# A two-layer decoder on eight cores: the maxima split through the upper half of fp32, triangle and mask matmuls merged per bank, and a new table for the planner

## The chip, the cores and the metric

One Trainium2 chip, all eight NeuronCores. Each core computes one of the eight examples of the batch and never speaks to another. The metric is the device time of the slowest core in microseconds.

## The reference

The model has two layers on x, an array (8, 512, 256), with a second input ctx of the same shape. Every stage is added to x, and its input is a layer norm of x:

```
x = x + attn0(norm(x))            # 16 heads of 16, rotary, causal
x = x + cross0(ctx, norm(x))      # q from norm(x), k and v from ctx
x = x + gated_ffn(norm(x))        # silu(x Wg) * (x Wu), then Wd; integer weights / 127
x = x + attn1(norm(x))            # causal, with a linear bias per head and distance
x = x + cross1(norm(x), ctx)      # masked keys; softmax(...) * group_prob, then v
x = x + ternary_ffn(norm(x))      # activations rounded to 8 bits, weights to -1, 0, 1; gelu
```

In each attention, softmax runs over 512 keys:

```
att = where(mask, q @ k.T / 4, -inf);  att = softmax(att);  y = att @ v
```

## The kernel before, in words

**Units.** The 512 rows of an example are cut in two halves of 256. Six stages times two halves make twelve units, numbered 0 to 11: units 0 and 1 are the rotary attention, 2 and 3 the first cross-attention, 4 and 5 the gated network, 6 and 7 the attention with the linear bias, 8 and 9 the weighted cross-attention, 10 and 11 the ternary network. Units of different stages overlap, as the first half of a stage needs the second half of the one before only for its keys.

**An attention unit.** `project` makes q and k in fp32, `take` copies them out of PSUM, and `cast1`, `part1`, `cast2`, `part2` split them into three bf16 parts, which SyncE moves by DMA into stacked rows `qs` and `ks` (`stack n x part`: three, two and one transfers), so that one bf16 matmul over 98 rows yields fp32 logits. `slopes` are two more rows of it. There is one buffer `parts_q` and one `parts_k` for all units, so the `cast1` of the next unit waits until the three stacks of the unit before have landed.

Softmax needs each query's maximum first. Per group of four heads, `search` computes the logits with queries on the partitions (chunks of at most one PSUM bank of 512 columns: four heads of 128 keys, two of 256, or one), `max` reduces them on VectorE, and `neg` splits the negated maxima of the group (128 x 8 values) into three bf16 parts. `turn_neg` transposes these on TensorE, `take_neg` copies them on ScalarE to `mrows`, and `max_rows` moves them by DMA into three more rows of `qs`. Then `scores` computes the logits a second time, keys on the partitions, less the maximum, into one of two banks `e` (two heads of 256 queries in each), `exp` takes the exponential on ScalarE into `probs`, and `values` multiplies by v into `acc`. `save`, `gather`, `norm_o`, `turn_o`, `take_o`, `out` and `add` finish the unit.

A causal unit adds a large negative triangle to its logits by a further matmul of the constants `diag` and `tri` (L1244 in the search, L1271 in the scores). The weighted attention adds the key mask by a matmul of `diag_mask` and `maskT` (L1273), and multiplies the exponentials by `group_prob` on VectorE and GpSimd (`weigh_v`, `weigh_p`, L780); in three groups of four ScalarE also sums the exponentials of the search (`total`).

**Order.** Nothing is ordered by hand. `Plan` lists all operations with an engine, a cost in ns, and what they depend on, and schedules them once: of the operations of an engine that could start within `PATIENCE` of the earliest, it takes the one with the highest rank less `EAGER` times its start. The rank is the longest path behind an operation plus a shift in ns from the table `HURRY`, by stage and unit. The result is one list for each engine, which that engine then executes strictly in order, waiting on a semaphore where a dependence is not yet met. The five PSUM banks `bank0` to `bank4` are also given out by the plan. So the order is set by numbers alone: costs, `PATIENCE`, `EAGER`, `HURRY`.

## Time and profile before

| | |
|---|---|
| median of 3 runs | 408.86 us (408.18 to 409.71) |
| profiled execution | 405.27 us |
| its span, slowest core (of 399.3 to 403.5) | 403.5 us |
| TensorE busy | 338.0 us, 84% |
| VectorE busy | 293.7 us, 73% |
| ScalarE busy | 226.3 us, 56% |
| GpSimd busy | 97.7 us, 24% |
| share of the chain that ended last | TensorE 49%, VectorE 20%, DMA 14% |
| first search starts | 38.7 us |
| last exponential of unit 9 ends | 367.6 us |

The span is from the first to the last instruction of the core. The table's busy times count an engine's instructions; an engine can be idle because it waits for another or for a transfer, and only such gaps on the engine that sets the pace at that place cost time. The cores run independently, and their spans lie within 4.2 us of each other.

### The profile page before, as it was taken

What the parts mean: (1) busy time and instruction counts of PE and PEld (TensorE: products, weight loads), DVE (VectorE), ACT (ScalarE), POOL (GpSimd) and SP (SyncE); (2) the same over time, 40 slices, a digit from 0 to 9 for tenths busy, and PEclk for the clock granted to TensorE, in tenths of its full rate; (3) what the DMA queues carried; (4) which work ended last, traced back from release to release, by engine and by line L of the source; (5) the groups of instructions that cost most, each with busy time, mean ns of one, the idle gap of its engine ahead of it and who ended that gap; (6) DMA issues with size and microseconds to landing.
All of it is one profiled execution on the core that took longest, in us unless ns stands there. A gap on an engine that the chain in (4) does not pass through costs nothing.

```text
span 403.5 us, 7612 instructions; the slowest of 8 cores (399.3 to 403.5 us)
## 1 busy us (share of the span) xinstructions
PE 338.0 (84%) x2786; PEld 207.2 (51%) x2786; DVE 293.7 (73%) x702; ACT 226.3 (56%) x494; POOL 97.7 (24%) x94
## 2 busy tenths in 40 slices
PE   1941798799998999989995899899999889888573
PEld 0731655365454434468884664555555434444343
DVE  3583936574798797342343899999989999986695
ACT  1231153566556868654330383477989779974443
POOL 1462130230020000102422200200263655567000
PEclk9995889899999999999999999999999999999859
DMA  6469999776024100346799573060004100000001
GB/s 164 109 88 143 156 145 205 84 105 81 4 93 95 27 3 2 94 102 98 81 119 205 111 84 34 2 81 1 5 2 62 19 2 4 1 2 0 2 0 52
DMA packets 33384, 26.90 MB, mean 67 GB/s; under 512 B 3882, under 2 KB 31786, under 8 KB 33322
## 3 DMA queue, kind: packets, MB, share of 16 engines
q1 hardware_dynamic: 30964, 23.81, 37.1%
q0 software_dynamic: 2384, 2.62, 4.1%
q8 instruction: 22, 0.36, 0.4%
q14 instruction: 14, 0.11, 0.1%
HBM read 14.95 MB, written 0.52 MB: 38 GB/s over the span
## 4 chain that ended last, share of the span: by engine, by line
PE 49%; DVE 20%; DMA 14%; issue 5%; ACT 5%; SPq 3%; POOL 3%; POOLq 0%; ACTq 0%; DVEq 0%
PE e L1268 9%; PE bank L1241 8%; PE acc L1306 7%; DMA ks<-parts_k 6%; DVE mx L1008 5%; DVE bank L1005 4%; PE bank L1208 4%; PE bank L1324 3%; SPq L627 3%; PE acc L1304 3%; PE bank L1337 2%; DMA qs<-in_slopes 2%; DMA qs<-mrows 2%; ACT probs L846 2%; DMA ident<-in_ident 2%
## 5 line engine op out<-in xcount | busy, mean ns | idle before, releaser
L846 ACT ACTIVATE probs<-e 128x512 f32<-128x512 f32 x224 | 117.8, 565 | 40.0 <-PE e L1268 19.6
L1008 DVE TENSOR_REDUCE mx<-bank 128x1 f32<-128x512 f32 (+3 forms) x152 | 91.1, 655 | 18.7 <-PE bank L1244 14.4
L1268 PE MATMUL e<-qs,ks 101*128 101x256 bf16 x448 | 88.6, 267 | 7.4 <-ACT probs L846 5.4
L1241 PE MATMUL bank<-ks,qs 98*128 98x512 bf16 (+3 forms) x256 | 73.9, 354 | 21.8 <-DMA qs<-in_slopes 13.9
L1268 PEld LDWEIGHTS e<-qs,ks 101*128 101x128 bf16 x448 | 39.6, 98 | 45.9 <-ACT probs L846 22.6
L780 POOL TENSOR_TENSOR wprobs<-probs,gT 128x512 f32<-128x512 f32 x32 | 46.6, 1466 | 59.7 <-ACT probs L846 31.1
L1241 PEld LDWEIGHTS bank<-ks,qs 98*128 98x128 bf16 x256 | 25.4, 102 | 49.1 <-issue 25.2
L1306 PE MATMUL acc<-probs,v 128*32 128x256 f32 (+1 forms) x640 | 48.5, 374 | 0.7 <-ACT probs L846 0.7
L1005 DVE CUSTOM_DVE_ANT_0 bank<-bank,mneg 128x512 f32<-128x512 f32 x64 | 42.7, 715 | 1.6 <-PE bank L1241 1.3
L730 POOL TENSOR_SCALAR veps<-mv 128x2 f32<-128x2 f32 x12 | 2.6, 217 | 140.5 <-DVE mv L939 140.5
L856 ACT ACTIVATE bank<-bank,mx 128x512 f32<-128x512 f32 x48 | 31.3, 655 | 0.5 <-DVE mx L1005 0.4
L1273 PE MATMUL e<-maskT,mats 128*128 128x256 bf16 x128 | 30.9, 273 | 0.0
L780 DVE TENSOR_TENSOR wprobs<-probs,gT 128x512 f32<-128x512 f32 x32 | 25.4, 811 | 3.8 <-PE acc L1304 1.8
L1244 PE MATMUL bank<-mats 128*128 128x128 bf16 x128 | 26.9, 239 | 0.0
L1208 PE MATMUL bank<-xnT,weights 128*128 128x256 f32 x96 | 25.3, 416 | 1.8 <-ACT xnT L794 1.8
L836 ACT ACTIVATE mrows<-bank 12x256 bf16<-12x256 bf16 x32 | 11.7, 365 | 19.4 <-PE bank L1251 19.2
L1208 PEld LDWEIGHTS bank<-xnT,weights 128*128 128x128 f32 x96 | 19.4, 209 | 5.8 <-issue 1.3
L1271 PE MATMUL e<-mats 128*128 128x128 bf16 x128 | 22.0, 220 | 0.0
L1304 PE MATMUL acc<-wprobs,v 128*32 128x256 f32 x256 | 20.4, 388 | 1.4 <-DVE wprobs L780 1.2
L1306 PEld LDWEIGHTS acc<-probs,v 128*32 128x32 f32 x640 | 12.8, 108 | 16.2 <-issue 12.9
L828 ACT ACTIVATE parts_k<-f_k 128x512 bf16<-128x512 f32 x16 | 10.1, 630 | 18.6 <-DMA ks<-parts_k 13.2
L752 POOL TENSOR_TENSOR f_k<-f_k,parts_k 128x512 f32<-128x512 f32 x8 | 9.3, 1164 | 43.2 <-ACT parts_k L828 43.2
(124 smaller groups left out, 524.1 us busy)
## 6 DMA issues: line engine op xcount, KB each, us to landing
qs<-parts_q SPq DMA_DIRECT2D x48, 128.0 KB, 4.5
ks<-parts_k SPq DMA_DIRECT2D x48, 128.0 KB, 6.0
weights<-in_w_attn SPq DMA_DIRECT2D x8, 512.0 KB, 5.7
ffn_area<-in_w SPq DMA_DIRECT2D x2, 1024.0 KB, 8.0
bias_row<-in_b_attn SPq DMA_DIRECT2D x4, 256.0 KB, 7.3
gT<-in_gT SPq DMA_DIRECT2D x1, 1024.0 KB, 6.5
ffn_area<-in_w_down POOLq DMA_DIRECT2D x1, 768.0 KB, 13.6
x<-in_x SPq DMA_DIRECT2D x2, 256.0 KB, 5.7
```

Source lines behind the costliest of these rows:

```text
L780: ops.tensor_tensor(self.wprobs[:, u % 2, heads, :], self.probs[:, u % PROBS, heads, :], self.gT[:, kt:kt + 1, self.columns(n)].broadcast_ ...
L846: nc.scalar.activation(self.probs[:, u % PROBS, 2 * i:2 * i + 2, q0:], self.e[(2 * u + i) % E_BANKS][:, :, q0:], ACT.Exp, scale=ISCALE).th ...
L856: nc.scalar.activation(bank[:], bank[:], ACT.Exp, bias=least, scale=-1.0, accum_out=self.total[:, half_of(n), g, qt, h:h + 1]).then_inc(do ...
L1005: ins = nc.vector.tensor_tensor_reduce(bank[:], bank[:], self.mneg[:, TH * half_of(n) + qt, :], -ISCALE, HIGHEST, ALU.add, ALU.min, out)
L1008: ins = nc.vector.tensor_reduce(out, bank[:, 0:keys * len(heads)].rearrange("p (h c) -> p h c", c=keys), AX.X, ALU.max)
L1208: ins = mm(bank[:, o * HALF:(o + 1) * HALF], self.weights[:, slot, m, f, o * P:(o + 1) * P], src[:, f, :], start=f == 0, stop=f == F - 1)
L1241: ins = mm(out, self.qs[0:K_SEARCH, half_of(n), h, qt * P:(qt + 1) * P], self.ks[0:K_SEARCH, attention_of(n) % 2, h, 0:keys], start=True, ...
L1244: ins = mm(out[:, keys - P:], self.diag, self.tri_qk, start=False, stop=True)
L1268: ins = mm(out[:, q0:], self.ks[0:K_ALL, attention_of(n) % 2, h, kt * P:(kt + 1) * P], self.qs[0:K_ALL, half_of(n), h, q0:], start=True, s ...
L1273: ins = mm(out, self.diag_mask, self.maskT[:, kt, self.columns(n)], start=False, stop=True)
L1304: ins = mm(out, vh, self.wprobs[:, u % 2, hh, :], start=first and not summed, stop=last, tile_position=at)
L1306: ins = mm(out, vh, self.probs[:, u % PROBS, hh, q0:], start=first, stop=last, tile_position=at)
```

## The change

Three things change in the code. The maxima are kept in fp32 as `top`, unscaled. The upper 16 bits of an fp32 number are themselves a bf16 number, its truncation; so `high` is a view of the same memory as bf16 with step 2, and the split is two subtractions, each rest written behind the number it came from. The three parts are then read by `turn_neg` straight from that view. The factor -1, or 4 in the weighted attention, is applied by `take_neg`, in a copy that was there.

The triangle and mask matmuls of a bank are merged: one matmul whose moving operand repeats the same 128 or 256 columns with step 0 for each head, and whose output covers all heads in the bank. For this, only the first matmul of a bank starts it (`start=k == 0`).

And the planner's numbers are new: the costs of what changed, `PATIENCE`, `EAGER`, and the whole table.

```
-    PATIENCE = {"act": 100, "dve": 150, "pool": 50, "pe": 0, "sp": 150}
-    EAGER = 2.0
+    PATIENCE = {"act": 0, "dve": 250, "pool": 150, "pe": 0, "sp": 250}
+    EAGER = 5.0
...
-              **{("search", n): v for n, v in {0: 160100, 1: -900, 2: -78600, 7: 115800, 8: 5200, 9: -1300}.items()},
+              **{("search", n): v for n, v in {0: -127800, 2: -46100, 6: -200, 7: -900, 8: 2500, 9: 1200}.items()},
...
-            op(("neg", n, g), "dve", 690, ...
+            op(("neg", n, g), "dve", 275, ...
...
+    def high(self, b):
+
+        return self.top[:, b].bitcast(BF16).rearrange("p t a (h w) -> p t a h w", w=2)[:, :, :, :, 1]
...
-                mx, mr, mp = self.mx[:, b], self.mr[:, b], self.mp[:, b]
-                scale = 1.0 / ISCALE if is_weighted(n) else -1.0
-                nc.vector.tensor_scalar(mp[:, :, 0, :], mx, scale, None, ALU.mult).then_inc(chain, 1)
+                top, high = self.top[:, b], self.high(b)
+                nc.vector.tensor_tensor(top[:, :, 1, :], top[:, :, 0, :], high[:, :, 0, :], ALU.subtract).then_inc(chain, 1)
                 dve.wait_ge(chain, next(count))
-                nc.vector.scalar_tensor_tensor(out=mr, in0=mx, scalar=scale, in1=mp[:, :, 0, :],
-                                                                     op0=ALU.mult, op1=ALU.subtract).then_inc(chain, 1)
-                dve.wait_ge(chain, next(count))
-                nc.vector.tensor_copy(mp[:, :, 1, :], mr).then_inc(chain, 1)
-                dve.wait_ge(chain, next(count))
-                nc.vector.tensor_tensor(mp[:, :, 2, :], mr, mp[:, :, 1, :], ALU.subtract).then_inc(done, 1)
+                nc.vector.tensor_tensor(top[:, :, 2, :], top[:, :, 1, :], high[:, :, 1, :], ALU.subtract).then_inc(done, 1)
...
                 for k, hh in enumerate(heads):
                     h = HG * g + hh
-                    out = bank[:, k * keys:(k + 1) * keys]
-                    ins = mm(out, ..., start=True, stop=not is_causal(n))
-                    if is_causal(n):
-                        ins = mm(out[:, keys - P:], self.diag, self.tri_qk, start=False, stop=True)
+                    ins = mm(bank[:, k * keys:(k + 1) * keys], ..., start=k == 0, stop=not is_causal(n), ...)
+                if is_causal(n):
+                    corner = bank[:, 0:keys * len(heads)].rearrange("p (h c) -> p h c", c=keys)[:, :, keys - P:]
+                    ins = mm(corner, self.diag, self.tri_qk[:, None, :].broadcast_to([P, len(heads), P]), start=False, stop=True, ...)
...
-                    if on_diagonal(n, kt):
-                        ins = mm(out[:, q0:q0 + P], self.diag, self.tri_kq, start=False, stop=True)
-                    if is_weighted(n):
-                        ins = mm(out, self.diag_mask, self.maskT[:, kt, self.columns(n)], start=False, stop=True)
+                if on_diagonal(n, kt):
+                    ins = mm(e[:, :, q0:q0 + P], self.diag, self.tri_kq[:, None, :].broadcast_to([P, 2, P]), start=False, stop=True, ...)
+                if is_weighted(n):
+                    ins = mm(e[:], self.diag_mask, self.maskT[:, kt:kt + 1, self.columns(n)].broadcast_to([P, 2, HALF]), ...)
```

What the new table moves is best seen in the engines' lists. The rows below give the line, the operation, output and inputs, and the shape; line numbers of the changed kernel are two or three off.

GpSimd, in the first operations of unit 0, right after the reciprocal roots of the norm; `turned` is the product with the sine for the rotary embedding (`rope_sin`, q and then k), `x<-x,bias_row` is `residual`, `f_k` and `parts_k` the split of k. Before:

```order
L746 TENSOR_TENSOR turned<-turned,rope 128x512
L739 TENSOR_TENSOR x<-x,bias_row 128x512
L746 TENSOR_TENSOR turned<-turned,rope 128x512
L739 TENSOR_TENSOR x<-x,bias_row 128x512
L752 TENSOR_TENSOR f_k<-f_k,parts_k 128x512
```

Of the change:

```order
L748 TENSOR_TENSOR turned<-turned,rope 128x512 x2
L741 TENSOR_TENSOR x<-x,bias_row 128x512 x2
L754 TENSOR_TENSOR f_k<-f_k,parts_k 128x512
```

Both residuals now stand behind both sines. On VectorE at the same place (L968 is `rope_add`, L961 and L962 `rope_turn`, L975 `part1` and `part2` of q, L983 `take_v`), before:

```order
L968 TENSOR_TENSOR f_q<-f_q,turned 128x512
L961 STREAM_SHUFFLE turned<-f_k 128x512
L962 TENSOR_TENSOR f_k<-f_k,rope 128x512
L975 TENSOR_TENSOR f_q<-f_q,parts_q 128x512
L975 TENSOR_TENSOR parts_q<-f_q,parts_q 128x512
L983 TENSOR_TENSOR v<-bank,bias_row 128x32x16
L968 TENSOR_TENSOR f_k<-f_k,turned 128x512
```

Of the change:

```order
L971 TENSOR_TENSOR f_q<-f_q,turned 128x512
L964 STREAM_SHUFFLE turned<-f_k 128x512
L965 TENSOR_TENSOR f_k<-f_k,rope 128x512
L978 TENSOR_TENSOR f_q<-f_q,parts_q 128x512
L971 TENSOR_TENSOR f_k<-f_k,turned 128x512
L978 TENSOR_TENSOR parts_q<-f_q,parts_q 128x512
L986 TENSOR_TENSOR v<-bank,bias_row 128x32x16
```

`rope_add` of k has passed `part2` of q and `take_v`. The second place is ScalarE at the end of unit 0's exponentials (`probs<-e`; 128x512 is key tile 0, 128x2x128 key tile 1; the first row is `take_neg 1 0`). `parts_k<-f_k` is `cast1` or `cast2` of the next units' keys. Before:

```order
L836 ACTIVATE mrows<-bank 12x256
L846 ACTIVATE probs<-e 128x512
L828 ACTIVATE parts_k<-f_k 128x512
L846 ACTIVATE probs<-e 128x512
L866 ACTIVATE o_sum<-acc 128x256
L846 ACTIVATE probs<-e 128x2x128 x2
L828 ACTIVATE parts_k<-f_k 128x512
L866 ACTIVATE o_sum<-acc 128x256
L846 ACTIVATE probs<-e 128x512 x2
```

Of the change:

```order
L838 ACTIVATE mrows<-bank 12x256
L849 ACTIVATE probs<-e 128x512 x2
L869 ACTIVATE o_sum<-acc 128x256
L809 ACTIVATE f_k<-bank,bias_col 128x256 x2
L849 ACTIVATE probs<-e 128x2x128 x2
L869 ACTIVATE o_sum<-acc 128x256
L830 ACTIVATE parts_k<-f_k 128x512
L849 ACTIVATE probs<-e 128x512 x2
```

`cast1 3 k` stood between the two exponentials of the last group's key tile 0 and now stands behind the last `save` of unit 0. `take 3 k` (`f_k<-bank`) has moved back too. The third place is the end of TensorE's list: the last products of unit 9 (`acc<-wprobs,v`), and behind them `gather` (`o_sum`), `turn_o` (`o_norm`), `out` (`weights,oT`), and the ternary network (`xq`, `w,xqT`). Before:

```order
L1304 MATMUL acc<-wprobs,v 32x256 x4
L1324 MATMUL bank<-weights,oT 128x256 x4
L1304 MATMUL acc<-wprobs,v 32x256 x4
L1312 MATMUL bank<-ident,o_sum 128x128 x2
L1304 MATMUL acc<-wprobs,v 32x256 x4
L1312 MATMUL bank<-ident,o_sum 128x128 x2
L1318 MATMUL bank<-ident,o_norm 128x128 x4
L1324 MATMUL bank<-weights,oT 128x256 x4
L1356 MATMUL bank<-mats,xq 128x128 x4
```

Of the change:

```order
L1310 MATMUL bank<-ident,o_sum 128x128 x4
L1302 MATMUL acc<-wprobs,v 32x256 x8
L1310 MATMUL bank<-ident,o_sum 128x128 x2
L1354 MATMUL bank<-mats,xq 128x128 x4
L1316 MATMUL bank<-ident,o_norm 128x128 x4
L1362 MATMUL bank<-w,xqT 128x512 x4
L1322 MATMUL bank<-weights,oT 128x256 x4
L1362 MATMUL bank<-w,xqT 128x512 x4
```

`out 8` no longer stands among the last products, and the first hidden block of unit 10 now stands ahead of `out 9`. On VectorE the matching moves are `add 8`, `stats 10`, `norm 10` and `xmax 10`, now among the last `weigh_v`, and the first `hround`, now ahead of `norm 11`.

In the list of SyncE, `max_rows 6 1` stood behind the six stack transfers of unit 7's keys and now stands behind the six of unit 7's queries. On TensorE, `turn_x 5` stood ahead of `down 4` and now stands behind it, and `project_v 2` has moved from unit 0's weights stage into unit 1's.

## Rows read from the trace of the kernel before

**Rows 1.** The page: TensorE's busy time, its and the DMA engines' 40 slices

```profile
PE 338.0 (84%) x2786; PEld 207.2 (51%) x2786; DVE 293.7 (73%) x702; ACT 226.3 (56%) x494; POOL 97.7 (24%) x94
...
PE   1941798799998999989995899899999889888573
...
DMA  6469999776024100346799573060004100000001
```

**Rows 2.** Windows: stretch, length, busy of each engine, granted clock, DMA share, GB/s

```profile
80.00:160.00 80.00, 77.77 (x693) 39.74 (x686) 64.94 (x155) 53.27 (x113) 5.95 (x8) 1.00 0.29 52
...
260.00:300.00 40.00, 39.82 (x391) 22.20 (x391) 37.01 (x102) 31.80 (x79) 7.58 (x7) 1.00 0.16 22
300.00:360.00 60.00, 52.90 (x479) 27.76 (x479) 56.42 (x140) 51.98 (x130) 31.53 (x24) 1.00 0.11 15
```

**Rows 3.** Waits of TensorE, 300 to 372 us: us in total, times, longest

```profile
PE bank L1251 <- DVE mp L1029: 3.9, 4, 1.3
```

**Rows 4.** Tile `mp` on VectorE: ns min/median/max, first and last start

```profile
L1022 DVE TENSOR_SCALAR mp<-mx x32: 165/172/1104, 41.8 to 355.8; 128x8 bf16<-128x8 f32 x32
L1024 DVE SCALAR_TENSOR_TENSOR mr<-mx,mp x32: 166/168/1251, 42.3 to 356.0; 128x8 f32<-128x8 f32 x32
L1027 DVE CAST mp<-mr x32: 171/172/1285, 42.5 to 357.3; 128x8 bf16<-128x8 f32 x32
L1029 DVE TENSOR_TENSOR mp<-mr,mp x32: 166/168/169, 42.7 to 357.5; 128x8 bf16<-128x8 f32 x32
```

**Rows 5.** Timeline around 77 us: start, duration, engine, instruction

```profile
77.03 0.17 DVE L1027 CAST mp<-mr 128x8 bf16<-128x8 f32 x1
...
77.24 0.17 DVE L1029 TENSOR_TENSOR mp<-mr,mp 128x8 bf16<-128x8 f32 x1
```

**Rows 6.** Timeline of TensorE, unit 0's diagonal and unit 9's mask

```profile
54.19 0.22 PE L1271 MATMUL e<-mats 128*128 128x128 bf16 x1
54.25 0.27 PE L1268 MATMUL e<-qs,ks 101*128 101x256 bf16 x1
...
331.52 0.27 PE L1273 MATMUL e<-maskT,mats 128*128 128x256 bf16 x1
331.63 0.27 PE L1268 MATMUL e<-qs,ks 101*128 101x256 bf16 x1
```

**Rows 7.** Timeline, 17 to 28 us; the idle time before in brackets

```profile
17.03 1.26 POOL L739 TENSOR_TENSOR x<-x,bias_row 128x512 f32<-128x512 f32 x1
17.17 1.67 DVE L968 TENSOR_TENSOR f_q<-f_q,turned 128x512 f32<-128x512 f32 x1 [1.23 <-POOL turned L746]
...
22.65 0.98 DVE L975 TENSOR_TENSOR parts_q<-f_q,parts_q 128x512 bf16<-128x512 f32 x1 [0.69 <-ACT parts_q L828]
...
24.15 0.67 DVE L968 TENSOR_TENSOR f_k<-f_k,turned 128x512 f32<-128x512 f32 x1
...
25.52 1.87 SPq L627 DMA_DIRECT2D ks<-parts_k  x3
```

**Rows 8.** The chain that ended last: start, us, what

```profile
31.29 7.33 DMA qs<-in_slopes
```

**Rows 9.** Timeline of ScalarE and TensorE, 71 to 73 us

```profile
71.78 0.63 ACT L828 ACTIVATE parts_k<-f_k 128x512 bf16<-128x512 f32 x1 [4.43 <-DMA ks<-parts_k]
...
72.95 0.23 PE L1268 MATMUL e<-qs,ks 101*128 101x128 bf16 x1 [4.20 <-ACT probs L846]
```

**Rows 10.** Timeline of TensorE, unit 6's first search

```profile
219.74 0.22 PE L1241 MATMUL bank<-ks,qs 98*128 98x128 bf16 x1 [4.48 <-DMA ks<-parts_k]
```

**Rows 11.** Timeline of SyncE's queue and TensorE, unit 6

```profile
231.56 5.75 SPq L627 DMA_DIRECT2D qs<-mrows  x3
...
237.53 0.28 PE L1268 MATMUL e<-qs,ks 101*128 101x256 bf16 x1
```

**Rows 12.** The chain that ended last, `out 8`

```profile
367.52 1.92 PE bank L1324 x8
```

**Rows 13.** Timeline of VectorE, `norm 11`

```profile
380.31 0.73 DVE L948 TENSOR_SCALAR xn<-x,mv,rstd 128x256 f32<-128x256 f32 x2 [1.13 <-POOL rstd L732]
```

More of the change, by code:

```diff
@@ L265, in attention @@
                 other = ("rope_add", n - 1 if x == "q" else n, "k" if x == "q" else "q")
-                op(("rope_turn", n, x), "dve", 1300, [("take", n, x), ("load_rope", half), other if other[1] >= 0 else None])
-                op(("rope_sin", n, x), "pool", pool(512), [("rope_turn", n, x)])
+                op(("rope_turn", n, x), "dve", 1300, [("take", n, x), ("load_rope", half), other if other[1] >= 0 else None], late=-550)
+                op(("rope_sin", n, x), "pool", 1550, [("rope_turn", n, x)])
                 op(("rope_add", n, x), "dve", dve(512), [("rope_sin", n, x)])
@@ L298, in attention @@
                     op(("total", n, g, i), "act", 662, [("max", n, g, i)])
-            op(("neg", n, g), "dve", 690, [("max", n, g, i) for i in range(len(chunks))] + ([("turn_neg", *old)] if old else []))
+            op(("neg", n, g), "dve", 275, [("max", n, g, i) for i in range(len(chunks))] + ([("turn_neg", *old)] if old else []))
             op(("turn_neg", n, g), "pe", 209, [("neg", n, g)], drain=("take_neg", n, g))
@@ L852, in act_program @@
                 bank = self.bank_of(*op)
-                least = self.mx[:, no % 4, qt, h:h + 1]
+                least = self.top[:, no % 4, qt, 0, h:h + 1]
                 if self.unmet(act, "max", n, g, i):
```

47 lines of the change are left out of this document (25 added, 22 removed).

## The prediction, made before the changed kernel ran

> **What bounds the kernel now.** I read the page first, for each engine's share and its slices in time. TensorE is busy for 338.0 us of a span of 403.5 us, and its slices stand at 9 almost everywhere after the first fifth [rows 1]. So the question at each place is whether TensorE has a gap that the change can close. The busy time by stretch answers it: from 80 to 160 us TensorE is busy for 77.77 of 80 us and from 260 to 300 us for 39.82 of 40, so nothing but less TensorE work helps there; from 300 to 360 us, the weighted attention, it is busy for 52.90 of 60 and VectorE for 56.42 of 60, so VectorE sets the pace [rows 2]. The waits of TensorE in the last stage of attention say which VectorE work it is: four times `turn_neg` waited for the last instruction of `neg`, 3.9 us in all [rows 3]. That leaves the gaps ahead of 80 us, one gap of 4.48 us ahead of unit 6's first search [rows 10] and the tail.
>
> **The maxima split.** In unit 0, `neg` is four instructions of 168 to 172 ns by the medians [rows 4]; about 0.03 us lies between two (start at 77.03, 0.17 long, the next at 77.24) [rows 5], so one costs 4 x 0.17 + 3 x 0.03 = 0.79 us. The changed one is two subtractions like the last of the four, 2 x 0.17 + 0.03 = 0.38 us: 0.41 us saved, 32 times, 13 us of VectorE work. Most of it is not on the path, as TensorE covers it from 80 to 160 and from 260 to 300 us. In the weighted stage it is. There the first three instructions are also held up, to 1.10, 1.25 and 1.29 us at worst, while the subtraction never took over 169 ns in 32 executions [rows 4]. The 3.9 us of waits [rows 3] are the ceiling; a `neg` that is 0.4 us shorter without a hold-up takes at least 4 x 0.41 = 1.6 us from them. I take 3.0, nearer the top, because two of the three kinds of instruction that are held up are gone. The range for it is 0 (the next wait, for the exponentials, stands as late) to 3.9.
>
> The Trainium skill speaks against the end of that step: Advanced Engine Details and Errata, VectorE Performance Modes, says that the second SBUF port of VectorE is shared with GpSimd and that the two block each other, and VectorE: DVE Perf Modes ("Two Vector instructions with no wait between them") has an operation with two SBUF tensors read through that shared interface, which both new subtractions do. By the row the old subtraction of the same kind was not held up once. By the page the hold-ups would stay, and the term would be 1.6 instead of 3.0.
>
> The unscaled split moves the factor -1 (or 4, in the weighted attention) into `take_neg`, which was a copy on ScalarE already: no instruction more, cost 0. `turn_neg` loads 12 columns with a step of two values in place of one; I take 0, as the load lies ahead of a 128-column pass.
>
> **The merged matmuls.** The instruction counts fall by 40 in the searches of the first halves, 64 on the diagonal of the scores and 64 for the mask, 168 in all. But starts of neighbours show what each cost: 0.06 us for 128 columns (54.19 to 54.25) and 0.11 for 256 (331.52 to 331.63), in a row of others [rows 6]. Two passes of 128 columns take the time of one of 256, and the weight loads already lie under the passes. What can be saved is the rounding, a few ns each: under 0.5 us, taken as 0. Below nothing: a moving operand that repeats itself with step 0 is not in this trace; see the rivals.
>
> The Trainium skill (TensorEngine Tiling (Array Packing), Instruction Overhead) gives each matmul about 60 cycles of overhead. By that page the merge would give back 168 x 25 ns = 4.2 us of TensorE time; by the row it gives nearly nothing, and the sum goes by the row.
>
> **The order, at the start.** Only the first transfers matter here. Before, GpSimd's `residual 0` ran at 17.03 under VectorE's `rope_add` of q, which took 1.67 us, and `rope_add` of k stood behind `part2` and `take_v`, at 24.15; the next transfers of k could then be issued at 25.52, and SyncE issued without a break up to the slopes [rows 7], issued at 31.29, whose landing, 7.33 us later, starts the first search [rows 8]. Now `residual 0` stands behind both sines, and `rope_add` of k ahead of `part2`. The first saves up to 1.67 - 0.67 = 1.0 us (0.67 is what the same addition took at 24.15 with nothing beside it); the second the two instructions it passes, 0.98 us and one as long as the addition, 0.67 [rows 7]. Sum 2.5 us, low end 0 if the transfers, which fill the DMA engines from about 27 us on, land no earlier [rows 1]. The three maxima splits ahead of the third `turn_neg` are on the path, as VectorE paces the start of unit 0: 3 x 0.41 = 1.2 us.
>
> **The order, at 68 to 73 us.** TensorE stands still for 4.20 us ahead of 72.95, for an exponential; ScalarE had not reached it, as the cast of unit 3's keys ahead of it waited 4.43 us for the transfer of unit 2's [rows 9]. Now that cast stands behind the last exponentials of unit 0, and TensorE has in front of the next exponential it needs the rest of unit 0, nine searches and `turn_o`, about 5.9 us of work; but it also arrives some 5.5 us earlier (1.9 us of it because `project_v 2` moved behind). And the casts of unit 2's keys themselves moved back by some exponentials, so the transfer is issued no earlier. So the gap doesn't vanish. It ends with the landing; I leave 2.0 us of it and take 2.2, with 0 and 4.2 as ends. Behind it comes the full stretch up to 160 us, which neither adds nor takes.
>
> **Unit 6.** `turn_x 5` (0.6 us) is no longer ahead of `down 4`, on which the chain to the stacked keys and the gap of 4.48 us hang [rows 10]: 0.6, low end 0. Against it: unit 7's q is now split first, and `max_rows 6 1` stands behind its six transfers, which wait for two more VectorE instructions. It was issued at 231.56 and first needed at 237.53 [rows 11]; a small transfer took 7.33 us under load [rows 8]. Two us later (my estimate for two VectorE instructions and their wait) it would land at 240.9 at worst, 3.4 us late. I take a loss of 2.5, ends 0 and 3.4.
>
> **The tail.** `out 8`, 1.92 us between the last products of unit 9 [rows 12], now lies among the searches of unit 9, where TensorE has gaps. And the row maximum and rounding of the first hidden half (`hround`) now fills the 1.13 us in which VectorE waited for `rstd 11` [rows 13]. Together 3.0 us. `add 8`, `stats 10`, `norm 10` and `xmax 10` move into the products of unit 9, where VectorE has little room, so I take 2.0, ends 0 and 3.0.
>
> **The sum.** 2.5 + 1.2 + 2.2 + 0.6 + 3.0 + 2.0 - 2.5 = 9.0 us. The profiled execution took 405.27 us (1.8 us around its span) and would take 396.3. The median of the runs is 3.6 us above it; taken over, 408.86 - 9.0 = 399.9 us. With all low ends and the full loss it is 1.2 - 3.4, so 411.1; with all high ends 2.5 + 1.2 + 4.2 + 0.6 + 3.9 + 3.0 = 15.4, so 393.5.
>
> **The rivals.**
> - Only the shorter `neg` counts, 1.2 + 3.0 = 4.2 us, and what the new order gains at the start it loses later: 404.7 us. For it speaks that the DMA engines are nearly full up to 72 us [rows 1], so earlier issues need not land earlier. Against it that the stall at 72.95 is caused by where a cast stands. Chance 0.18.
> - The gap moves and nothing else: the stall before 73 us stays whole, unit 6 loses its 2.5 and `neg` brings 3.0 to 4.2: about 408, within half a per cent. Chance 0.10.
> - Slower: the repeated operand. If a merged matmul streamed at half rate, the 64 mask passes of 512 columns would cost 64 x 0.22 = 14 us more and the diagonal ones 64 x 0.11 = 7 us, on the engine that is full: 399.9 + 21 = about 421 us. It decides from a rate a third lower on (9 us). Nothing in the trace speaks for it; only that no such operand is in it. Chance 0.07.
> - Larger gain, with a mechanism in this kernel: the merge does shorten bursts, by 168 x 0.025 us, which would be 395.7 us. The starts 0.06 us apart speak against it; the first page's rule named above is for it. Chance 0.05.
> - The forecast: 0.60, its own range 396 to 404 us.
>
> Half a per cent, 2 us, is about what runs of this kernel can tell from no change. The range 394 to 407 leaves out the last half of the second rival and the slower one. Faster: 0.60 + 0.18 + 0.05 = 0.83; same 0.10; slower 0.07.
>
> **What would show it.** In the changed profile: two subtractions of 0.17 us per group, none over 0.3 us in the weighted stage, and waits of `turn_neg` for VectorE after 300 us under 1 us; starts of the merged mask pass 0.22 us before the next matmul (0.44 would be the slower rival); the first search at about 36.2 us instead of 38.7; the gap for the exponential near 70 us at 1 to 3 us; a wait for `mrows` in unit 6; `out 8` away from the last products. I am wrong if the first search starts as late as before, if a new wait of over 3 us stands between 80 and 360 us, or if the last exponential of unit 9 isn't at least 6 us earlier.

## The result: 1.4% faster, and what the profile after shows

The changed kernel took 403.86 us (median of 4 runs, 402.54 to 404.87), the kernel before 409.12 beside it (4 runs). The ratio is 0.986, 95% interval 0.982 to 0.990: 5.8 us less, 4.2 to 7.4. I had said 9.0 us less (399.9). In some executions the cores of one die have a lower granted clock and take longer, as cores 4 to 7 have in the profiled one of the changed kernel; the ratios and the differences in us leave such executions out (the medians don't), and I read core 3 and compare stages over cores 0 to 3 alone. Rows of before are of core 1, its slowest (403.5 us), if no other is named. The spans and granted clocks of the changed kernel:

```profile
core 3: 395.6 us, clock 0.948
...
die 0 (median of its cores): 396.8 us, clock 0.948
die 1 (median of its cores): 401.0 us, clock 0.936
```

To see where the time came from I cut both traces at TensorE instructions ahead of which the same work has been done in both orders (three small ones apart, at unit 6's `turn_o`), and took the mean over cores 0 to 3, so that the stages add up:

| stage, to the start of | before | changed | gained | forecast |
|---|---|---|---|---|
| the first search | 38.25 | 36.01 | 2.24 | 2.5 |
| (end of) unit 0's last search | 8.23 | 8.11 | 0.12 | 1.2 |
| `turn_o 1` | 66.81 | 67.94 | -1.13 | 2.2 |
| `turn_o 3` | 59.15 | 58.53 | 0.62 | 0 |
| unit 6's first search | 46.92 | 46.31 | 0.61 | 0.6 |
| `turn_o 6` | 30.51 | 31.40 | -0.89 | -2.5 |
| `turn_o 9` | 122.34 | 118.55 | 3.79 | 3.0, and `out 8` of the tail's 2.0 |
| the end | 29.97 | 29.98 | -0.01 | the rest of the 2.0 |

The sum is 5.35 us of 402.18, near the 5.8 of the timed runs. Two stages miss by a lot: the one with the stall near 70 us, and the last two together (3.8 for 5.0).

The granted clock of TensorE is not the same in both kernels, and part of the stage times is its work. The profile gives it as a share of full speed: 1.00 is 2.4 GHz, 0.50 is 1.2 GHz, and a value between them says that the stretch had both. The last three stages, cores 0 to 3, us and granted clock:

| stage, to | before | changed |
|---|---|---|
| `turn_o 6` | 29.5 (1.00), 31.0 (0.95), 29.5 (1.00), 32.0 (0.91) | 31.2 (0.95), 31.8 (0.89), 31.6 (0.95), 31.1 (0.95) |
| `turn_o 9` | 122.0 (1.00), 121.8 (1.00), 122.0 (1.00), 123.5 (0.99) | 118.4, 118.9, 118.4, 118.5 (0.99 each) |
| the end | 32.1 (0.73), 30.9 (0.78), 28.4 (0.93), 28.5 (0.92) | 29.6 (0.79), 31.2 (0.72), 29.5 (0.79), 29.6 (0.79) |

So in unit 6 the loss between cores of the same clock is 0.1 to 0.6 us (31.0 at 0.95 before, 31.1 to 31.6 now), and the last stage, which seems unchanged, is 0.9 to 1.3 us shorter where the clocks are alike. The clock can fall behind a gap of TensorE (see the stall, in e6 below), so this belongs to what the change costs, but it is not a wait that a row would show.

The windows of [rows 2], of core 3 of the changed kernel (same columns):

```profile
80.00:160.00 80.00, 79.09 (x690) 38.73 (x688) 60.86 (x133) 55.16 (x115) 5.35 (x8) 1.00 0.33 54
260.00:300.00 40.00, 38.43 (x331) 20.10 (x333) 36.33 (x95) 31.69 (x79) 8.46 (x8) 1.00 0.18 27
300.00:360.00 60.00, 56.56 (x475) 25.49 (x466) 57.66 (x131) 53.63 (x134) 38.12 (x29) 1.00 0.10 12
```

TensorE is busy for 56.56 of the 60 us of weighted attention where it was for 52.90; VectorE, at 57.66, paces it still. The waits of TensorE in that stretch (300 to 372 us; us in total, times, longest) answer to [rows 3]:

```profile
PE acc L1302 <- DVE wprobs L782: 3.2, 3, 1.6
...
PE acc L1302 <- POOL wprobs L782: 0.5, 1, 0.5
...
PE bank L1248 <- DVE top L1026: 0.3, 1, 0.3
```

`turn_neg` (L1248) waits 0.3 us for the split instead of 3.9; the products (L1302) wait 3.2 us for VectorE's weighting, where before they waited 1.2:

```profile
PE acc L1304 <- DVE wprobs L780: 1.2, 3, 0.6
```

The stall before 73 us [rows 9] is 4.21 us still, at 72.00, with two releasers that come together. TensorE and ScalarE, idle time in brackets:

```profile
72.00 0.61 PE L1265 MATMUL e<-qs,ks 101*128 101x256 bf16 x2 [4.21 <-DMA qs<-mrows]
...
73.07 0.63 ACT L830 ACTIVATE parts_k<-f_k 128x512 bf16<-128x512 f32 x1 [6.00 <-DMA ks<-parts_k]
```

Over cores 0 to 3 this gap of TensorE is 4.2 to 5.7 us before and 4.1 to 4.7 in the changed kernel. The row maxima of unit 1's first group had been issued at 63.02, and took 8.93 us to land. SyncE's queue, and the chain:

```profile
58.17 4.81 SPq L629 DMA_DIRECT2D ks<-parts_k  x5
...
63.02 0.77 SPq L629 DMA_DIRECT2D qs<-mrows  x1
...
63.02 8.93 DMA qs<-mrows
```

### The profile page after: what moved, and what is told of

Read it like the earlier page. It is cut to its first block, busy times and chain, and to the rows that moved or that the text cites. A ratio compares the mean times of both kernels' runs of the same rounds, so it can differ in the third digit from the quotient of the medians.

```text
span 402.9 us, 7206 instructions; the slowest of 8 cores (394.7 to 402.9 us)
## 1 busy us (share of the span) xinstructions
PE 340.6 (85%) x2618; PEld 198.5 (49%) x2618; DVE 285.7 (71%) x638; ACT 226.7 (56%) x494; POOL 97.1 (24%) x94
## 4 chain that ended last, share of the span: by engine, by line
PE 41%; DVE 24%; DMA 14%; ACT 8%; issue 6%; SPq 4%; POOL 2%; ACTq 0%; DVEq 0%; POOLq 0%
DMA ks<-parts_k 8%; PE e L1265 8%; PE acc L1304 7%; PE bank L1237 6%; PE bank L1205 6%; DVE bank L1008 5%; DVE top L1011 5%; SPq L629 4%; DVE wprobs L782 3%; PE bank L1322 3%; ACT probs L849 3%; DMA qs<-parts_q 3%; PE bank L1335 2%; ACT bank L859 2%; DMA ident<-in_ident 2%
## 5 line engine op out<-in xcount | busy, mean ns | idle before, releaser
L1011 DVE TENSOR_REDUCE top<-bank 128x1 f32<-128x512 f32 (+3 forms) x152 | 90.4, 653 | 26.3 <-PE bank L1241 19.7
L1265 PE MATMUL e<-qs,ks 101*128 101x256 bf16 x448 | 82.0, 272 | 8.3 <-DMA qs<-mrows 6.2
L1237 PE MATMUL bank<-ks,qs 98*128 98x512 bf16 (+3 forms) x256 | 72.8, 354 | 19.0 <-DMA qs<-in_slopes 12.7
L1265 PEld LDWEIGHTS e<-qs,ks 101*128 101x128 bf16 x448 | 35.3, 99 | 52.0 <-ACT probs L849 21.3
L782 POOL TENSOR_TENSOR wprobs<-probs,gT 128x512 f32<-128x512 f32 x32 | 44.4, 1398 | 52.3 <-ACT probs L849 28.5
L859 ACT ACTIVATE bank<-bank,top 128x512 f32<-128x512 f32 x48 | 31.8, 669 | 1.2 <-DVE top L1008 1.2
L782 DVE TENSOR_TENSOR wprobs<-probs,gT 128x512 f32<-128x512 f32 x32 | 30.5, 975 | 0.4 <-PE acc L1302 0.2
L1270 PE MATMUL e<-maskT,mats 128*128 128x512 bf16 x64 | 24.3, 380 | 0.0
L1302 PE MATMUL acc<-wprobs,v 128*32 128x256 f32 x256 | 20.3, 388 | 3.8 <-DVE wprobs L782 3.2
L1241 PE MATMUL bank<-mats 128*128 128x128 bf16 (+2 forms) x88 | 23.3, 265 | 0.0
L796 ACT ACTIVATE xnT<-bank 128x512 f32<-128x512 f32 x10 | 5.9, 597 | 24.0 <-PE bank L1188 23.9
```

The source lines that it names most:

```text
L782: ops.tensor_tensor(self.wprobs[:, u % 2, heads, :], self.probs[:, u % PROBS, heads, :], self.gT[:, kt:kt + 1, self.columns(n)].broadcast_ ...
L859: nc.scalar.activation(bank[:], bank[:], ACT.Exp, bias=least, scale=-1.0, accum_out=self.total[:, half_of(n), g, qt, h:h + 1]).then_inc(do ...
L1011: ins = nc.vector.tensor_reduce(out, bank[:, 0:keys * len(heads)].rearrange("p (h c) -> p h c", c=keys), AX.X, ALU.max)
L1237: ins = mm(bank[:, k * keys:(k + 1) * keys], self.qs[0:K_SEARCH, half_of(n), h, qt * P:(qt + 1) * P], self.ks[0:K_SEARCH, attention_of(n) ...
L1241: ins = mm(corner, self.diag, self.tri_qk[:, None, :].broadcast_to([P, len(heads), P]), start=False, stop=True, skip_group_check=len(heads ...
L1265: ins = mm(e[:, hh, q0:], self.ks[0:K_ALL, attention_of(n) % 2, h, kt * P:(kt + 1) * P], self.qs[0:K_ALL, half_of(n), h, q0:], start=hh == ...
```

## The experiments

All times are medians beside the kernel before on the same chip (407.5 to 408.1 us there). Ratios are to it, with 95% intervals, and the differences in us follow from the ratios, not from the medians; where the mean span of the eight cores is given, it is over the executions that the ratio uses.

### The order without the code, the code without the order

e1 keeps the kernel before and takes only the table of shifts, the patience values and the costs of the change. e2, e3 and e4 keep before's table and costs, and so its order on every engine, and take both parts of the code, only the split, or only the merged matmuls. The cores of the edits:

```diff
 # e1: all of the table and the costs, for instance
-    PATIENCE = {"act": 100, "dve": 150, "pool": 50, "pe": 0, "sp": 150}
+    PATIENCE = {"act": 0, "dve": 250, "pool": 150, "pe": 0, "sp": 250}
 # e2 and e3: the split
-                nc.vector.tensor_scalar(mp[:, :, 0, :], mx, scale, None, ALU.mult).then_inc(chain, 1)
...
+                nc.vector.tensor_tensor(top[:, :, 2, :], top[:, :, 1, :], high[:, :, 1, :], ALU.subtract).then_inc(done, 1)
 # e2 and e4: one triangle or mask pass per bank
-                        ins = mm(out, self.diag_mask, self.maskT[:, kt, self.columns(n)], start=False, stop=True)
+                    ins = mm(e[:], self.diag_mask, self.maskT[:, kt:kt + 1, self.columns(n)].broadcast_to([P, 2, HALF]), start=False, stop=True,
```

> The new order alone: the instructions of the kernel before (four-step maxima, separate triangle and mask matmuls) in the order of the changed one. The changed kernel is 5.3 to 5.8 us faster. By the forecast's own terms the order gives 2.5 + 2.2 + 0.6 + 2.0 - 2.5 = 4.8 us and the shorter maxima split 4.2, so this kernel is about 4.8 us faster than before. By the theory that the order gives all of it, it is 5 to 6 us faster. By the theory that the order only suits the shorter instructions (the gain belongs to the code), it is within 2 us of before.

> The new instructions (two-step maxima split, merged matmuls) in the order of the kernel before, the same on every engine. By the forecast's terms 1.2 us at the start and 3.0 us in the weighted attention: 4.2 us faster. By the theory that GpSimd's hold-ups of VectorE only move from the split to the weighting of the probabilities, the weighted attention gives under 1 us and the whole 1 to 2 us. If the merged matmuls cost anything, it is less than what the split alone gives.

> Only the two-step maxima split, in the order of before with separate matmuls. The forecast has merged matmuls at nothing, so this equals the run with both parts of the code within 0.5 us: 4.2 us faster than before by its terms, 1 to 2 us if the hold-ups only move.

> Only the merged triangle and mask matmuls, with the four-step split and the order of before. By the row of starts 0.06 us apart for 128 columns and 0.11 for 256: within 0.5 us of before. By the theory of a fixed cost for each instruction: 168 x 0.025 = 4.2 us less TensorE time, so up to 4 us faster. By the theory that a repeated operand streams at half rate: 21 us slower. The start of the matmul behind a merged mask pass tells the three apart: 0.22 us, a little less, or 0.44.

Measured: e1 412.12 us, ratio 1.012 (1.009 to 1.016), 4.9 us **slower**. e2 405.63, 0.992 (0.989 to 0.995), 3.1 us faster. e3 405.97, 0.996 (0.993 to 0.999), 1.6 us faster. e4 408.37, 1.003 (1.001 to 1.006), 1.3 us slower. No theory had the order at 1.2% slower. e2 lies between the 4.2 us of the forecast's terms and the 1 to 2 of the theory that the hold-ups only move. e3 was expected within 0.5 us of e2; by the times it is 1.5 us behind, by the mean span of all eight cores 0.1 (400.1 and 400.3 us). The parts don't add: -3.1 and +4.9 us make -5.8 together. The new order needs the new code.

A fifth kernel, e5, has the order and the split of the change, but separate matmuls:

> The order and the two-step split of the changed kernel, but separate triangle and mask matmuls. The new order alone was 4.9 us slower than before, with both parts of the code 5.8 us faster: the code is worth 10.7 us there, and 3.1 us in the old order. By the theory that the weighted attention is paced by VectorE and the order made it more so, the split gives nearly all of it: 4 to 6 us faster than before. By the theory that the order needs the merged matmuls, it is within 1 us of before, or slower.

It took 403.61 us, 0.991 (0.989 to 0.994), 3.5 us faster than before, where the theory of the split had 4 to 6, and 8.4 faster than e1. So it is the split that the order needs. The stages (mean of cores 0 to 3, us) say where:

| stage, to | before | e1 order | e2 code | e3 split | e5 order, split | changed |
|---|---|---|---|---|---|---|
| first search | 38.25 | 36.17 | 38.14 | 37.91 | 35.95 | 36.01 |
| `turn_o 1` (two stages) | 75.04 | 76.83 | 75.17 | 74.82 | 76.40 | 76.05 |
| `turn_o 6` (three) | 136.58 | 139.02 | 136.66 | 134.94 | 136.52 | 136.24 |
| `turn_o 9` | 122.34 | 125.70 | 119.34 | 120.53 | 118.65 | 118.55 |
| end | 29.97 | 29.75 | 29.39 | 29.97 | 30.71 | 29.98 |

The earlier first search is the order's alone (36.17 with the old code). In the weighted attention the code brings 3.0 us in the old order and 7.15 in the new one; the order alone costs 3.4. Part of that cost is the granted clock: in this stage it is 0.944 to 0.984 on all cores of e1, where the cores at 0.983 and 0.984 took 124.3 to 124.4 us and those at 0.944 127.4 to 127.5, beside 121.8 to 122.0 at 1.00 on seven of the eight cores before. Whether the matmuls are separate or merged changes that stage by 0.10 us in the new order.

**The merged matmuls** themselves, TensorE in the changed kernel, beside [rows 6]:

```profile
331.58 0.38 PE L1270 MATMUL e<-maskT,mats 128*128 128x512 bf16 x1
331.79 0.38 PE L1265 MATMUL e<-qs,ks 101*128 101x256 bf16 x2
```

The next matmul starts 0.21 us behind the merged pass of 512 columns: two passes of 256 took 0.11 each. The repeated operand streams at full rate, and the merge gives back nearly nothing. The timed runs don't give the merge one sign: alone it is 1.3 us slower (e4), between e3 and e2 it is 1.5 faster, between e5 and the changed kernel 2.3 faster with overlapping intervals. The profiles show the merge more finely, in the stage up to `turn_o 9`, if cores of the same granted clock are compared. At 1.00 before took 121.8 to 122.0 us and e4 121.5 to 121.6; e3 took 119.7 to 119.8 and e2 119.3 to 119.4. So the merge gives 0.3 to 0.4 us there. But six cores of e4 had 0.986 and took 123.2 to 123.5, and only one of before (123.5); four of e3 (121.3 to 121.4), and none of e2. That is the 1.2 us between e3 and e2 in the table. Why the clock fell on more cores in e4 stays open, and so does its 1.3 us, as the mean granted clock of its timed runs is that of before (0.954 and 0.955).

### What holds VectorE up

The forecast took from [rows 4] that a subtraction of two SBUF tensors isn't held. In e2, in before's order, it is. VectorE, and GpSimd's two multiplies at the same time:

```profile
312.05 0.92 DVE L1024 TENSOR_TENSOR top<-top 128x8 f32<-128x8 f32 x1
313.00 1.19 DVE L1026 TENSOR_TENSOR top<-top 128x8 f32<-128x8 f32 x1
```

```profile
311.67 2.50 POOL L782 TENSOR_TENSOR wprobs<-probs,gT 128x512 f32<-128x512 f32 x2 [2.08 <-PE acc L1302]
```

Two instructions of 0.17 us take 0.92 and 1.19: the second ends at 314.19, GpSimd's second multiply at 314.17. A held instruction ends with GpSimd's. In the kernel before, the last subtraction was free because the three ahead of it had already sat out the multiply, not because of its kind. [Rows 4] are of one core; on three of the other seven (4, 6 and 7) the same subtraction was held once, for 1.12 us. On core 4 the three ahead of it had run undisturbed at 0.17 us, and it ended at 341.57, GpSimd's multiply at 341.54:

```profile
340.45 1.12 DVE L1029 TENSOR_TENSOR mp<-mr,mp 128x8 bf16<-128x8 f32 x1
340.24 1.30 POOL L780 TENSOR_TENSOR wprobs<-probs,gT 128x512 f32<-128x512 f32 x1 [1.40 <-PE acc L1304]
```

I summed what VectorE's instructions took beyond the undisturbed ones of their kind (0.685 us for a weighting, 0.170 for a step of the split, 0.401 for a `norm` step, the shortest for others that touch no bank) between `turn_o 6` and `turn_o 9`, median of eight cores: before 10.9 us (weighting 4.0, split 4.5), e2 11.0 (5.2, 3.4), e1 15.0 (8.1, 2.4), changed 13.4 (9.3, 0.4). The hold-ups didn't go; they moved to the weighting. What e2 gains fits the instructions that are gone: 8 groups of units 8 and 9 by 0.41 us, 3.3, for 2.5 us of the stage at equal clock and 3.0 by the means.

e8 leaves out most of GpSimd's multiply, so that two of four heads are summed unweighted:

```diff
-                self.weigh(pool, nc.gpsimd, slice(0, 2), op, done)
+                self.weigh(pool, nc.gpsimd, slice(0, 2), op, done, 32)
...
-                        ins = mm(out, vh, self.wprobs[:, u % 2, hh, :], start=first and not summed, stop=last, tile_position=at)
+                        ins = mm(out, vh, self.wprobs[:, u % 2, hh, :] if hh >= 2 else self.probs[:, u % PROBS, hh, :], start=first and not summed, stop=last, tile_position=at)
```

> The changed kernel, but GpSimd weights only 32 of 256 columns of its two heads, and TensorE reads those heads' probabilities unweighted: most of GpSimd's share of the weighting is left out. Between unit 6's turn_o and unit 9's, VectorE instructions took 13.4 us longer than undisturbed ones of their kind, 9.3 of it on the weighting (975 ns mean, 682 alone). By the theory that VectorE is held while GpSimd's multiply runs, all this goes: the weighting takes 0.68 us throughout and the stage, which VectorE paces, is 8 to 13 us shorter. By the rival, that the hold-ups only fill time in which VectorE would wait for the exponentials, the instructions get as short but the stage shrinks by less than 4 us.

394.26 us, 0.969 (0.966 to 0.973). The hold-ups fell from 13.4 to 1.7 us, and the stage from 118.55 to 111.96: 6.6 us, below the 8 to 13 of the theory and above the under 4 of the rival. So about half of the 11.7 us that VectorE lost was on the path. GpSimd's own multiply got shorter as well (1.27 to 0.32 us), but TensorE had waited only 0.5 us for it.

Then I tried to shorten the hold-ups in a kernel that computes everything, on top of e6 (below): GpSimd's multiply in two or four pieces.

```diff
-        ops.tensor_tensor(self.wprobs[:, u % 2, heads, :], self.probs[:, u % PROBS, heads, :],
...
+            for h in range(heads.start, heads.stop):
+                for c in range(0, HALF, HALF // 2):   # e11; HALF in e10
```

> The changed kernel with the gated weights later (396.3 us), and GpSimd's weighting of two heads in two instructions of one head each instead of one. VectorE's instructions on SBUF data are held while GpSimd's multiply runs: 13.4 us in the weighted attention, 9.3 of them on its own weighting, and with nearly all of GpSimd's share left out the kernel was 6.8 us faster than the changed one. By the theory that a held instruction waits for the end of the GpSimd instruction that is running, one half as long (0.75 us instead of 1.4) holds it about half as long: the weighting of VectorE falls from 0.975 to about 0.82 us, and the kernel takes 2 to 4 us less, 392 to 394. By the rival that the two engines share the time of the port, whatever the length of an instruction, the sum of hold-ups stays and the time is the same within 1 us.

> As the kernel with two GpSimd multiplies, with four of 128 columns each. If a hold-up ends with the running GpSimd instruction, the hold-ups fall to about a quarter of the 13.4 us, and the kernel takes 3 to 5 us less than the 396.3 us, unless GpSimd's own fixed cost for each instruction makes it late for the products: then it is slower than the kernel with two. If the port's time is what counts, the time is the same within 1 us.

e10: 397.56 us, 0.973 (0.970 to 0.976), as e6, where the theory that a held instruction waits for the end of GpSimd's, as at a lock, had 2 to 4 us less. e11: 399.13, 0.979 (0.976 to 0.982), slower than e6, where it had 3 to 5 us less unless GpSimd came late. The weighting (`wprobs`, min/median/max ns) in the changed kernel, e10 and e11:

```profile
L782 POOL TENSOR_TENSOR wprobs<-probs,gT x32: 1262/1274/1803, 283.3 to 360.8; 128x512 f32<-128x512 f32 x32
L782 DVE TENSOR_TENSOR wprobs<-probs,gT x32: 676/686/1768, 285.0 to 362.7; 128x512 f32<-128x512 f32 x32
```

```profile
L793 POOL TENSOR_TENSOR wprobs<-probs,gT x64: 714/732/1266, 277.0 to 355.4; 128x256 f32<-128x256 f32 x64
L797 DVE TENSOR_TENSOR wprobs<-probs,gT x32: 679/964/1226, 278.7 to 355.9; 128x512 f32<-128x512 f32 x32
```

```profile
L793 POOL TENSOR_TENSOR wprobs<-probs,gT x128: 446/456/985, 276.7 to 358.4; 128x128 f32<-128x128 f32 x128
L797 DVE TENSOR_TENSOR wprobs<-probs,gT x32: 677/798/994, 278.7 to 356.0; 128x512 f32<-128x512 f32 x32
```

The longest hold-up shrinks with the piece (1768 - 676 = 1.09 us, then 0.55, then 0.32), as this lock theory says. The sum does not follow as fast: the hold-ups of weighting and split are 9.7 us in the changed kernel, 9.6 in e10 and 5.7 in e11. The Trainium skill (SBUF — State Buffer, Who interferes with whom) has the same rule, a DVE instruction with two SBUF inputs against a GpSimd instruction that reads SBUF, the later one blocked until the first is done; the trace of e2 agrees to 0.02 us at 314.17. But there are more boundaries to be caught at (in e10 the median weighting is held, 0.964), GpSimd is held in turn (714 to 1266 ns), and four pieces cost 4 x 0.446 = 1.78 us against 1.26. In e11 TensorE waited 5.3 us for GpSimd's part where it was 0.5 in e6. What VectorE won GpSimd lost.

### What sets the stall at 72 us

e6 changes one place in the changed kernel's order: GpSimd issues the gated weights (three transfers, 1.5 MB) later. e7 instead moves the small transfer forward and the casts back.

```diff
 # e6
+        self.move_behind("pool", ("load_gated",), ("part2", 3, "k"))
 # e7
+        self.move_behind("sp", ("stack", 2, "k", 1), ("max_rows", 1, 0))
+        self.move_behind("sp", ("stack", 2, "k", 0), ("max_rows", 1, 0))
+        self.move_behind("act", ("cast2", 3, "k"), ("exp", 1, 0, 3, 0))
+        self.move_behind("act", ("cast1", 3, "k"), ("exp", 1, 0, 1, 0))
```

> The changed kernel, with GpSimd's three transfers of the gated weights (1.5 MB, first needed at 173 us) behind the second split of unit 3's keys instead of ahead of unit 2's. In the changed kernel the row maxima of unit 1's first group are issued at 63.0 us and land 8.9 us later, and ScalarE waits 6.0 us for unit 2's stacked keys until 73.1: TensorE stands for 4.2 us. By the theory that full DMA engines set these landings, they come 4 us or more earlier, the stall before 72.0 shrinks below 1 us, and the kernel is 3 to 4 us faster than the changed one, 8.5 to 10 than before. By the rival, that only the order on SyncE's own queue counts, the stall stays and it equals the changed kernel.

> The changed kernel, with the row maxima of unit 1's first group issued ahead of unit 2's stacked keys instead of behind two of their three parts, and the two casts of unit 3's keys behind four and eight of unit 1's first exponentials. By the theory that the small transfer is late because of what stands ahead of it in SyncE's queue, the stall of 4.2 us before 72.0 shrinks below 1.5 us; the kernel is 2 to 4 us faster than the changed one unless the keys, issued 5 us later, are missed at the first search of unit 2 at 102 us. By the rival, that full DMA engines delay it wherever it stands, the row maxima land as late as before and the kernel equals the changed one or is slower.

**e6: 396.34 us, 0.973 (0.970 to 0.976)**, 11 us faster than before. The theory of full DMA engines had 8.5 to 10. The stage up to `turn_o 1` shrank from 67.94 to 61.33 us, more than the stall. The transfers issued or landing from 45 to 72 us (KB each, median us to landing), changed kernel and e6:

```profile
ffn_area<-in_w_down POOLq DMA_DIRECT2D x1, 768.0 KB, 15.4
ks<-parts_k SPq DMA_DIRECT2D x6, 128.0 KB, 10.2
```

```profile
ks<-parts_k SPq DMA_DIRECT2D x12, 128.0 KB, 4.5
```

A part of the stacked keys lands in 4.5 us instead of 10.2 at the median; the six parts of unit 2's keys alone, which both kernels issue from 57 to 64 us, in 3.6 to 5.0 us instead of 9.1 to 11.1. It is the transfers and not the time that GpSimd spends on issuing them: after the three issues it waited 3.01 us for ScalarE in the changed kernel.

```profile
58.23 1.15 POOL L754 TENSOR_TENSOR f_k<-f_k,parts_k 128x512 f32<-128x512 f32 x1 [3.01 <-ACT parts_k L830]
```

In e6 ScalarE waits 0.62 us for the keys where it waited 6.00:

```profile
66.25 0.63 ACT L837 ACTIVATE parts_k<-f_k 128x512 bf16<-128x512 f32 x1 [0.62 <-DMA ks<-parts_k]
```

The rest of the 6.6 us goes with the granted clock. Two windows of the changed kernel, core 3, in the stall and behind it, and the second one in e6 (columns as in [rows 2]; the clock is the third number from the end):

```profile
67.80:72.00 4.20, 0.00 (x1) 0.01 (x1) 2.54 (x7) 0.00 (x0) 0.00 (x0) 0.88 1.00 126
72.00:78.00 6.00, 6.00 (x28) 3.48 (x29) 0.69 (x1) 3.94 (x8) 2.31 (x2) 0.51 0.55 74
```

```profile
72.00:78.00 6.00, 6.00 (x64) 3.25 (x61) 5.86 (x17) 4.10 (x9) 4.30 (x6) 1.00 1.44 161
```

The work in the last two is not the same (28 and 64 matmuls on record), but TensorE is busy throughout both. It had stood idle, its clock fell near the end of the stall, and the next 6 us of work ran at 0.51, nearly all at 1.2 GHz; without the stall they ran at 2.4. By these rows the slow stretch costs up to 6.00 x (1 - 0.51) = 2.9 us (an estimate), which with the stall's 4.2 covers the 6.6; that the clock fell because of the stall is argued from the order of the rows and from e6 and e9, where neither came. From unit 1's first search to `turn_o 1` all eight cores have 0.94 to 0.97 before and 0.91 to 0.94 in the changed kernel, and 1.00 in e6 and e9.

**e7: 408.94 us, 1.003 (1.000 to 1.005)**, slower than the changed kernel, where its first theory had 2 to 4 us less. The first wait shrank from 4.21 to 1.53 us, but SyncE, in order, then had no time for the second group's maxima (issued at 79.94 behind unit 3's keys), and TensorE stood 5.62 us for them. Of its two theories neither holds whole: the small transfer does land sooner at the head of the queue (6.9 us for 8.9), and what is moved behind it is late instead:

```profile
69.67 0.39 PE L1275 MATMUL e<-qs,ks 101*128 101x256 bf16 x2 [1.53 <-DMA qs<-mrows]
83.91 1.03 PE L1275 MATMUL e<-qs,ks 101*128 101x256 bf16 x4 [5.62 <-DMA qs<-mrows]
```

If the load explains the stall, it explains the one of the kernel before as well. e9 is the kernel before with the same line, e12 the new code in the old order with it:

> The kernel before, with GpSimd's three transfers of the gated weights behind the second split of unit 3's keys: the same move that took 9.5 us or so off the changed kernel (396.3 beside 407.5 us for the kernel before, where the changed one is 5.8 us below it). In the kernel before, TensorE stands for 4.20 us ahead of 72.95, as the cast of unit 3's keys waits 4.43 us for unit 2's to land. The prediction put that on the place of the cast. By the theory that the load of the DMA engines sets the landing, the stall goes here too and the kernel is 4 to 6 us faster than before. By the prediction's view the stall shrinks little and it is within 1 us of before.

> Both parts of the code (two-step split, merged matmuls) in the order of the kernel before, with the gated weights later. So far: before 0; the code alone -3.1 us; the gated weights alone -7.3; the changed kernel -5.8; the changed kernel with the gated weights later -11.1. If the new order is worth the 2.7 us by which the changed kernel beats the code in the old order, also once the load on the DMA engines is gone, this kernel stands at -8.4 (399.7 us). If what the order won was mostly the earlier first search, and what it costs lies in units 6 and 8, the stages of the profiles add up to about 391 us of span against 392.1 for the new order: -11 to -12 us (396 to 397 us), as fast as the new order or faster, and the table of shifts need not have been changed.

e9: 400.78 us, 0.982 (0.978 to 0.986), 7.3 us faster than before, where the theory had 4 to 6. That is at least what the whole change under study brought (5.8 us; the intervals overlap, the mean spans of the eight cores are 395.3 us here and 397.9 in the changed kernel). The stage with the stall went from 66.81 to 59.83 us. e12: 399.44, 0.980 (0.976 to 0.985), 8.1 us faster, where the theory that the order is worth 2.7 us had 8.4 and the sum of stages 11 to 12. By the slowest core the new order in the new code is thus worth 2.7 us with the load and 2.8 without it, each with some 2 us either way. By the mean span of the eight cores it is worth 2.3 us with the load (400.1 and 397.9) and 0.4 without it (392.9 and 392.6), and the stages of cores 0 to 3 show 1.1 us (393.2 in e12, 392.1 in e6). So that the order keeps its worth without the load isn't shown. e6 is the fastest kernel that computes everything.

## Why the prediction was right in sign and range, and where it was too high

That the time fell into the range owes something to luck. By stages, four terms came short by 5.9 us together (first search 0.3, splits of unit 0 1.1, stall 3.3, the last two stages 1.2), and 2.2 us that I had not forecast came back: the loss in unit 6 was 1.6 us smaller, and a stage put at nothing gained 0.6. Of the signs of being wrong none came (the last exponential of unit 9 ended 7.3 us earlier over cores 0 to 3), but the gap near 70 us, which was to be 1 to 3 us, was 4.2.

- **The first search** came at the forecast size, 2.24 us for 2.5 (the terms named add up to 2.65), by the order alone (e1). Of its two parts, the addition of q took 0.69 us instead of 1.67 [rows 7], but the addition of k and the subtraction behind it (`part2` of q) now took 1.75 each beside GpSimd's two `residual` instructions: that hold-up moved too. Unit 0's stacked keys were issued at 21.96 all the same, where `rope_add` of k stands earlier.
- **The shorter `neg` in unit 0**, 1.2 us, was mis-sized: 0.12 in the changed kernel, 0.5 in e3. The four splits did get shorter, but the new order puts unit 1's `part2` (1.23 us) ahead of the first row maximum, and the next projection waited 2.0 us for the maxima.
- **The stall at 72.95 failed.** I took 2.2 us from the place of a cast; the stall was 4.21 us again, and the stage lost 1.13. I had read the cast and the landing behind it in [rows 9], and the full DMA engines in [rows 1], but asked only what would stand in front of the landing. The question was what else was being moved in those us: GpSimd's 1.5 MB, needed 100 us later. Moving them was worth 6.6 us of that stage in e6 and 7.0 in e9, of which the stall itself is 4.2; the rest goes with the granted clock, which fell in the stall and which no term of mine had. (The expectation of e9 says 9.5 us for this move in the changed kernel; by its own figures it is 11.1 - 5.8 = 5.3.)
- **Unit 6**: the loss of 2.5 was mis-sized. The maxima were waited for 1.06 us (234.01), and the stage lost 0.89 with three more instructions in it. Two things that I had not counted stand against each other there: waits of `turn_neg` for the split, 1.9 us before and 0.3 after, and the granted clock, lower on all cores of the changed kernel. The 0.6 us ahead of it came (0.61). The stall of [rows 10] was 3.15 us.
- **The weighted attention**, 3.0 us: e2 has that in the old order by the means (2.5 at equal clock), but not for the reason given. The waits of `turn_neg` after 300 us fell from 3.9 to 2.1 us in e2, and only with the new order to 0.3. The hold-ups stayed, as the two pages of the Trainium skill (Advanced Engine Details and Errata, VectorE Performance Modes; VectorE: DVE Perf Modes, Two Vector instructions with no wait between them) had it, and I had argued against them from [rows 4], which are of one core. "None over 0.3 us" was wrong: 0.64 us once in that stage in the changed kernel, 1.26 in e2.
- **The tail**, 2.0 us: together with the stage before it, 3.78 us came for 5.0. `out 8` left the end, and the 1.13 us for `rstd` [rows 13] went, but VectorE then waited 4.34 us for `out 9` and TensorE 4.40 for the rounding of the first hidden half, where before it had waited 3.48 us for `xq`. The granted clock of that stage is lower than before, which hides 0.9 to 1.3 us:

```profile
370.23 0.69 DVE L1061 TENSOR_TENSOR x<-bank,x 128x512 f32<-128x512 f32 x1 [4.34 <-PE bank L1322]
...
375.45 0.80 PE L1369 MATMUL bank<-mats,ks 128*128 128x128 bf16 x6 [4.40 <-DVE ks L1159]
```

- **The merged matmuls** at nothing: the starts bear it out, and the 0.3 to 0.4 us at equal clock lie under the 0.5 that I had named. The rival with a fixed cost per instruction, for which TensorEngine Tiling (Array Packing), Instruction Overhead, of the Trainium skill spoke, would have made e4 up to 4 us faster; it was not faster. The rival at half rate (0.44 us) did not occur.
- My terms for code and order were taken to add up. They don't: -3.1 and +4.9 made -5.8.

## What to carry to other kernels

When a small transfer or a stacked operand lands late, list every transfer in flight at that time with the moment it is first needed, those of the other queues too, before moving the instruction that waits: one bulk load moved by four places was worth at least as much as this whole change. A stall of TensorE can cost more than its length, where the work behind it runs at the lower clock: compare stages at equal granted clock before you name a cause. An order that was chosen for one set of durations can be slower than the old one for another, so measure code and order apart. Where VectorE and GpSimd share a stage, count the hold-ups of both over the stage and on all cores, not for the instruction that you shorten.

## What the runs showed that I had not expected

- A transfer of 6 KB took 8.93 us to land behind five parts of the keys (6.85 ahead of them, in e7), and 128 KB parts 10.2 us at the median, with GpSimd's 1.5 MB in flight; 4.5 us for such a part without it. The Trainium skill (DMA: Bandwidth & Descriptors, Issuing engines are not separate DMA queues) says that transfers of all issuing engines interleave on the same DMA engines; e6 agrees.
- A VectorE subtraction of 8 columns takes 0.17 us alone and up to 1.26 beside a GpSimd multiply; cutting that multiply in four brings the longest hold-up from 1.09 to 0.32 us and no time.
- The new order with the old code is 1.2% slower than the old order, and with the new code 0.7% faster than the old order with it (the two intervals just touch).
- The same stage of the same execution differs by 1.6 us between cores with the granted clock: 121.8 to 122.0 us at 1.00 and 123.5 at 0.986, in the kernel before.
